# Expert tiles of 256 rows, a float32r first layer, and the second layer dealt out behind the first layer's banks

## The edit

Tiles grow from 128 to 256 rows, and there are 23 of them. Of each operand of the first layer a float32r part and a rounding remainder are formed (`ws`, `xt`), and the first layer is five float32r products for each chunk of 128 hidden units. A tile's W1 is no longer held in SBUF: it is loaded from memory for every tile into one of two buffers. The second layer stays float32. Its twelve products of a tile are issued in three groups of four, behind the second, fourth and sixth chunk of the next tile's first layer, and the transposes of the tile after that come behind them. The bias moves into the Gelu instruction. The embedding's reciprocal root is computed by ScalarE (square root) and VectorE (reciprocal and one step of refinement) in place of GpSimd. The diff cut to its core:

```diff
--- before.py
+++ after.py
@@ -24,9 +24,10 @@
 EXPERTS, F0 = 8, 768
 DL = D + EXPERTS
 FC = F0 // P
-TILES = TOK // P + EXPERTS - 1
-ROOM = TOK + P
-SLOTS = EXPERTS * ROOM + TILES * P
+TT = 2 * P
+TILES = TOK // TT + EXPERTS - 1
+ROOM = TOK + TT
+SLOTS = EXPERTS * ROOM + TT
...
@@ -177,6 +178,8 @@
             with nc.sbuf_tensor("wz_b", [P, WZ], F32, side="right") as k.raw_b:
                 pass
             k.wz_low = both.enter_context(nc.sbuf_tensor("wz_low", [P, WZ], F32R, side="right"))
+            k.we_split = left.enter_context(nc.sbuf_tensor("expert_w1_split", [P, 2, 3, F0], F32R))
+            k.x_split = left.enter_context(nc.sbuf_tensor("expert_rows_split", [P, 2, 4, TT], F32R))
             experts(nc, k, A)
         k.rd = region("router_rows", SEQS * RD).take(SEQS, RD)
         attend(nc, k, A, both)
@@ -257,29 +260,18 @@
                     sp.dma_start(dst, src).then_inc(k.small_in, 16)
...
             pool.wait_ge(ids_in, 16)
             pool.wait_ge(k.started, 2)
 
-            for s in range(SEQS + GS):
-                if s < SEQS:
-                    wait(pool, tok_dma[s % 4], 16 * (s // 4))
-                    pool.indirect_dma_start(tok[:, s, :], None, A["wte"],
-                                            bass.IndirectOffsetOnAxis(k.ids[:, s:s + 1].bitcast(U32), 0)
-                                            ).then_inc(tok_dma[s % 4], 16)
-                g = (s + 1) // GS - 2
-                if (s + 1) % GS == 0 and g >= 0:
-                    c = slice(GS * (g % 2), GS * (g % 2) + GS)
-                    pool.wait_ge(aggr, GS * (g + 1))
-                    wait(pool, normed, GS * (g - 1))
-                    pool.tensor_tensor(ve[:, c], mv[:, c, 1], k.eps.to_broadcast([P, GS]), ALU.add
-                                       ).then_inc(eps_in, 1)
-                    pool.wait_ge(eps_in, g + 1)
-                    pool.tensor_tensor(rs[:, c], ve[:, c], k.half_neg.to_broadcast([P, GS]), ALU.pow
-                                       ).then_inc(rstd, 1)
+            for s in range(SEQS):
+                wait(pool, tok_dma[s % 4], 16 * (s // 4))
+                pool.indirect_dma_start(tok[:, s, :], None, A["wte"],
+                                        bass.IndirectOffsetOnAxis(k.ids[:, s:s + 1].bitcast(U32), 0)
+                                        ).then_inc(tok_dma[s % 4], 16)
 
         @block.vector
         def _(dve):
@@ -302,9 +294,20 @@
                     wait(dve, aggr, t - 7)
                     dve.sem_inc(k.paced)
                     dve.bn_stats(st[:, j, :], tok[:, t, :]).then_inc(stats, 1)
+                if s >= 0 and s % GS == 0:
+                    g = s // GS
+                    c = slice(GS * (g % 2), GS * (g % 2) + GS)
+                    dve.wait_ge(root, g + 1)
+                    dve.reciprocal(rs[:, c], sd[:, c]).then_inc(rstd, 1)
+                    dve.wait_ge(rstd, 4 * g + 1)
+                    dve.scalar_tensor_tensor(nt, mv[:, c, 1], k.eps, rs[:, c], ALU.add, ALU.mult).then_inc(rstd, 1)
+                    dve.wait_ge(rstd, 4 * g + 2)
+                    dve.scalar_tensor_tensor(nt, nt, k.half_neg, rs[:, c], ALU.mult, ALU.mult).then_inc(rstd, 1)
+                    dve.wait_ge(rstd, 4 * g + 3)
+                    dve.scalar_tensor_tensor(rs[:, c], nt, 1.5, rs[:, c], ALU.add, ALU.mult).then_inc(rstd, 1)
                 if s >= 0:
                     r = s % 8
-                    dve.wait_ge(rstd, s // GS + 1)
+                    dve.wait_ge(rstd, 4 * (s // GS + 1))
                     wait(dve, products, s - 3)
                     dve.tensor_scalar(nrm[:, r % 4, 0:D], tok[:, s, :], mv[:, r, 0:1], rs[:, r:r + 1],
                                       ALU.subtract, ALU.mult).then_inc(normed, 1)
...
@@ -587,10 +603,27 @@
     shift = w.take(4)
     chosen, ranked, sorting = sem("b_chosen"), sem("b_ranked"), sem("b_sorting")
...
+    def load_rows(eng, row, r):
+
+        rows = k.sorted_x[bass.ds(row, TT), :].rearrange("(p a) d -> p a d", a=2)
+        eng.dma_start(k.xr[:, r, :, 0:D], rows).then_inc(k.x_dma[r], 16)
+        eng.dma_start(k.xr[:, r, :, D:2 * P], rows[:, :, DA:D]).then_inc(k.x_dma[r], 16)
+
+    def load_weights(eng, e, r):
+
+        eng.dma_start(k.raw[:, r, 0, :], A["w1a_e"][:, e, :]).then_inc(k.raw_dma[r], 16)
+        for half in range(2):
+            eng.dma_start(k.raw[DB * half:DB * (half + 1), r, 1, 0:F0], A["w1b_e"][:, e, :]).then_inc(k.raw_dma[r], 16)
+
+    k.load_rows, k.load_weights = load_rows, load_weights
+    route_sync, route_scalar, route_vector = routing(k, load_weights)
...
@@ -839,36 +868,36 @@
 def experts(nc, k, A):
 
 
-
     t_ = k.turned.again()
-    xr, xt = t_.take(3, D), t_.take(3, 2, P)
-    ht, yr = t_.take(3, FC, P), t_.take(3, D)
-    w1a, w1b = t_.take(F0), t_.take(F0)
-    b2 = k.b2
+    xr, xt = t_.take(2, 2, 2 * P), k.x_split
+    ht, yr = t_.take(2, FC, TT), t_.take(2, 2, D)
+    raw, ws, b1, b2 = k.raw, k.we_split, k.b1_now, k.b2
     bank, sem = k.bank, k.sem
-    x_dma = k.x_dma
-    y_dma = [sem(f"y_dma{i}") for i in range(3)]
-    ones_set, split = sem("c_ones"), sem("c_split")
-    t_in, t_out, u_in, gelued = sem("c_t_in"), sem("c_t_out"), sem("c_u_in"), sem("c_gelued")
-    w1a_set, w1b_set = sem("c_w1a_set"), sem("c_w1b_set")
-    w_in, y_ready = sem("c_w_in"), sem("c_y_ready")
-    HALF = F0 // 2
+    x_dma, raw_dma = k.x_dma, k.raw_dma
+    y_dma = [sem(f"y_dma{i}") for i in range(2)]
+    split = sem("c_split")
+    t_in, x_high, x_low, u_in, gelued = (sem("c_" + n) for n in ("t_in", "x_high", "x_low", "u_in", "gelued"))
+    w_high, w_low, o_in, y_ready = (sem("c_" + n) for n in ("w_high", "w_low", "o_in", "y_ready"))
+    AH, BH, AL, BL = range(4)
+    BANKS = FC // 2
     bound = dict(min_val=0, max_val=EXPERTS - 1)
 
-    def slots(eng, t):
-
-        row = eng.value_load(k.tile_row[0:1, bass.ds(t, 1)], min_val=0, max_val=SLOTS - P)
-        return bass.ds(row, P)
+    def expert(eng, t):
+
+        return eng.value_load(k.tile_expert[0:1, bass.ds(t, 1)], **bound)
 
     with nc.Block(no_gpsimd_drain=True) as block:
         @block.sync
         def _(sp):
-            for t, j, b in steps(sp, TILES, 1, 3):
-                if live(t, 0, TILES, 3):
-                    here = slots(sp, t)
-                    wait(sp, t_in, t - 2)
-                    sp.dma_start(xr[:, j, :], k.sorted_x[here, :]).then_inc(x_dma[j], 16)
-                if isinstance(t, int) and t == 2:
+            for t, j, b in steps(sp, TILES, 1, 2):
+                if live(t, 0, TILES, 2):
+                    e = expert(sp, t)
+                    wait(sp, w_low, 2 * t - 2)
+                    k.load_weights(sp, e, j)
+                    row = sp.value_load(k.tile_row[0:1, bass.ds(t, 1)], min_val=0, max_val=SLOTS - TT)
+                    wait(sp, t_in, t - 1)
+                    k.load_rows(sp, row, j)
+                if isinstance(t, int) and t == 3:
 
                     sp.dma_start(k.raw_a[:, :], A["wz"][0:DA]).then_inc(k.wz_in, 16)
                     sp.dma_start(k.raw_b[0:DB, :], A["wz"][DA:D]).then_inc(k.wz_in, 16)
@@ -889,80 +918,104 @@
 
         @block.tensor
         def _(pe):
-            for t, j, b in steps(pe, TILES, 2, 3):
+            products = [(a, c) for a in range(2) for c in range(FC)]
+
+            def down(s, r, e, third):
+
+                for a, c in products[4 * third:4 * third + 4]:
+                    mm = pe.matmul(bank[4 + r][:, D * a:D * (a + 1)], ht[:, r, c, P * a:P * (a + 1)],
+                                   k.w2e[:, e, c, :], start=(c == 0), stop=(c == FC - 1))
+                if third == 2:
+                    mm.then_inc(o_in, 1)
+
+            for t, j, b in steps(pe, TILES, 2, 2):
+                if live(t, 2, TILES):
+                    e = expert(pe, t - 2)
                 if live(t, 1, TILES):
-                    s, r = t - 1, (j - 1) % 3
-                    pe.wait_ge(t_out, 2 * s + 2)
-                    pe.wait_ge(w1a_set, s + 1)
-                    pe.wait_ge(w1b_set, s + 1)
+                    s, r = t - 1, (j - 1) % 2
+                    pe.wait_ge(w_low, 2 * s + 2)
+                    pe.wait_ge(x_low, s + 1)
                     for c in range(FC):
-                        q, m = c // 3, slice(P * c, P * (c + 1))
-                        o = bank[q][:, P * (c % 3):P * (c % 3 + 1)]
-                        if c % 3 == 0:
-                            wait(pe, gelued, 2 * s - 1 + q)
-                        pe.matmul(o, w1a[:, m], xt[:, r, 0, :], start=True, stop=False)
-                        mm = pe.matmul(o, w1b[0:DB1, m], xt[0:DB1, r, 1, :], start=False, stop=True)
-                        if c % 3 == 2:
+                        m = slice(P * c, P * (c + 1))
+                        o = bank[c // 2][:, TT * (c % 2):TT * (c % 2 + 1)]
+                        if c % 2 == 0:
+                            wait(pe, gelued, BANKS * (s - 1) + c // 2 + 1)
```

(176 more changed lines are left out.)

8 lines of the change are left out of this document (4 added, 4 removed).

## The program it belongs to

```python
def _L0_ffn_ref(x, Ws, bs, W1, b1, W2, b2):
    ...
    logits = xt @ Ws + bs
    probs = jax.nn.softmax(logits, axis=-1)
    routes = jnp.argmax(probs, axis=-1)
    prob_max = jnp.max(probs, axis=-1)
    h = jax.nn.gelu(jnp.einsum('td,edf->etf', xt, W1) + b1[:, None, :], approximate=False)
    y = jnp.einsum('etf,efd->etd', h, W2) + b2[:, None, :]
    out = jnp.take_along_axis(y, routes[None, :, None], axis=0)[0]
    out = out * prob_max[:, None]
    return out.reshape(b, s, d)
...
h = _L0_tok_ref(x, L0_tok_wte, L0_tok_W_proj, L0_tok_ln_w, L0_tok_ln_b, L0_tok_W_val, L0_tok_W_out, L0_tok_trace0)
h = h + _L0_attn_ref(_layernorm(h, axis=-1), L0_attn_W_qkv, L0_attn_b_qkv)
h = h + _L0_ffn_ref(_layernorm(h, axis=-1), L0_ffn_Ws, L0_ffn_bs, L0_ffn_W1, L0_ffn_b1, L0_ffn_W2, L0_ffn_b2)
h = h + _L1_attn_ref(_layernorm(h, axis=-1), L1_attn_Wqk, L1_attn_Wvk)
h = h + _L1_ffn_ref(_layernorm(h, axis=-1), ...)
```

## Baseline

| what | value |
|---|---|
| time, median of 3 runs | 1075.84 us (1073.66 to 1079.19) |
| time of the profiled execution | 1072.15 us |
| its span | 1070.3 us |
| TensorE busy | 979.4 us (92%) |
| VectorE busy | 637.1 us (60%) |
| ScalarE busy | 592.5 us (55%) |
| GpSimd busy | 233.0 us (22%) |
| TensorE busy from 300 to 350 us, in the expert stage | 50.00 of 50.00 us |
| granted TensorE clock there | 1.00 |

### Its profile

How to read it: one execution, slowest core, us unless ns; L and a number is a source line. 1 busy time by engine, 2 the same in 40 slices (tenths; PEclk the granted TensorE clock), 3 DMA queues, 4 the chain that set the end, 5 groups by cost and what they waited for, 6 DMA issues and landing times. The chain is left out here.

```text
span 1070.3 us, 24628 instructions
## 1 busy us (share of the span) xinstructions
PE 979.4 (92%) x7410; PEld 890.4 (83%) x7411; DVE 637.1 (60%) x1693; ACT 592.5 (55%) x2079; POOL 233.0 (22%) x423
## 2 busy tenths in 40 slices
PE   7789999458999999599999999999999999679998
PEld 6678988357999998588898988889888888559997
DVE  4424666614111111577778787887787787577675
ACT  2324444232343433378677777777777777575562
POOL 6713456726000000426211111111111110200000
PEclk9989999778999999799999999999999999879999
DMA  6559201260111110011000000000000000000001
GB/s 180 148 183 329 71 28 56 75 166 28 42 41 42 40 41 26 26 28 53 16 2 0 0 0 0 0 0 0 0 0 0 0 1 2 1 1 30 27 27 37
DMA packets 37372, 46.69 MB, mean 44 GB/s; under 512 B 5220, under 2 KB 33086, under 8 KB 36546
## 3 DMA queue, kind: packets, MB, share of 16 engines
q1 hardware_dynamic: 25362, 31.27, 9.7%
q0 software_dynamic: 4608, 9.44, 3.2%
q10 hardware_dynamic: 7344, 5.25, 1.6%
HBM read 28.11 MB, written 14.75 MB: 40 GB/s over the span
## 5 line engine op out<-in xcount | busy, mean ns | idle before, releaser
L1190 ACT ACTIVATE wz_a<-bank,attend_free 128x128 f32<-128x128 f32 x512 | 181.0, 366 | 112.8 <-DVE attend_free L1314 111.2
L1314 DVE TENSOR_REDUCE attend_free<-bank 128x4 f32<-128x512 f32 x128 | 88.1, 690 | 48.7 <-PE bank L1108 44.6
L1118 PE MATMUL bank<-tokens_turned,wz_high_and_b 128*128 128x256 f32 x384 | 108.2, 282 | 0.9 <-DVE tokens_turned L1353 0.9
L1120 PE MATMUL bank<-tokens_turned,wz_low 128*128 128x256 f32 x384 | 108.7, 283 | 0.0
L1119 PE MATMUL bank<-tokens_turned,wz_high_and_b 128*128 128x256 f32 x384 | 108.1, 281 | 0.0
L1121 PE MATMUL bank<-tokens_turned,wz_high_and_b 128*128 128x256 f32 x384 | 107.8, 281 | 0.0
L1122 PE MATMUL bank<-tokens_turned,wz_high_and_b 128*128 128x256 f32 x384 | 107.1, 279 | 0.0
L1190 ACT ACTIVATION_READ_ACCUMULATOR wz_a<-bank,attend_free 128x1 f32 x512 | 104.3, 204 | 0.0
L933 ACT ACTIVATE turned<-bank 128x384 f32<-128x384 f32 x78 | 37.3, 490 | 119.5 <-PE bank L904 119.5
L903 PE MATMUL bank<-turned 128*128 128x128 f32 x468 | 93.7, 282 | 8.1 <-issue 5.0
L1074 POOL TENSOR_TENSOR attend_free<-attend_free,keep 128x1 f32<-128x1 f32 x64 | 12.5, 196 | 380.7 <-DVE attend_free L1247 380.7
(11 more groups left out here) (308 smaller groups left out, 2695.5 us busy)
## 6 DMA issues: line engine op xcount, KB each, us to landing
wide<-in_w_e SPq DMA_DIRECT2D x4, 1152.0 KB
sorted_x<-wide SPq DMA_DIRECT2D x1, 3744.0 KB, 13.7
turned<-sorted_x SPq DMA_DIRECT2D x39, 96.0 KB, 1.9
sorted_y<-turned ACTq DMA_DIRECT2D x39, 96.0 KB, 1.6
wide<-in_w_e SPq DMA_DIRECT2D x4, 768.0 KB
out<-forward_free SPq DMA_DIRECT2D x32, 96.0 KB, 1.6
keep<-rows SPq DMA_DIRECT2D x16, 189.0 KB
wz_a<-in_wz SPq DMA_DIRECT2D x1, 1632.0 KB, 7.2
```

Of the source, the lines that this page charges most:

```text
L1118: pe.matmul(o, wz[:, 0, m], src[:, AH, :], start=True, stop=False)
L1120: pe.matmul(o, wz_low[:, m], src[:, AH, :], start=False, stop=False)
L1190: ins = act.activation(probs[:, par, a, :], bank[i][:, S * p:S * (p + 1)], ACT.Exp, bias=neg[:, par, a:a + 1], accum_out=sums[:, par, a:a ...
L1314: dve.tensor_reduce(neg[:, par, HP * odd:HP * (odd + 1)], bank[odd][:, :].rearrange("p (a b) -> p a b", a=HP), X, ALU.max, negate=True).th ...
```

## Expected

TensorE was taken to bound the expert stage, the gathers the embedding. 1075.8 - 8 (TensorE work) + 37 (exposed wait) + 3 (first split, last second layer) - 8 (embedding) = 1100 us, range 1086 to 1113.

## Timing with the edit

Change in run time: +2.8%.

| | before | after |
|---|---|---|
| time, median | 1074.75 us (1072.84 to 1079.19) | 1103.99 us (1100.91 to 1106.34) |
| ratio | | 1.0276, 95% interval 1.0249 to 1.0304 |
| time of the profiled execution | 1072.15 us | 1106.34 us |
| its span | 1070.3 us | 1104.5 us |
| TensorE busy | 979.4 us (92%) | 985.7 us (89%) |

The account below looks back on a forecast made before the run.

Parts of the forecast that it names:

- a wait that the new order of TensorE's program exposes: Expert stage: the next first layer waits for x_low after the transposes, 1.6 us a tile, 37 us over 23 tiles.
- TensorE's own work in a tile: Expert stage: 3.5 first layer, 3.9 second layer, 0.45 transposes, 7.85 us a tile; 181 us in all, 8 less.
- the longer first split: Expert stage: a longer first split and last second layer together cost about 3 us.
- The step that failed outright: Stages behind the experts, second attention included: the forecast sum has no term for any change there.
- The embedding: Embedding stage: GpSimd's power operation, 1.04 us, 8 times, leaves the queue issuing the gathers; about 8 us may go.
- all the rest: Expert stage apart from the wait: 8 us less TensorE work, plus 3 for first split and last second layer; 5 off.

## Looking back

### Why the prediction was right, and which of its terms were off

The kernel took 1103.99 us where 1100 us was forecast (1086 to 1113), 29.2 us over the kernel before.

**The main cause: a wait that the new order of TensorE's program exposes.** The forecast held that, with a tile's second layer spent inside the next tile's first layer and the transposes last, TensorE would wait in every tile for ScalarE's rounding and VectorE's subtraction of the transposed rows, 1.6 us a tile and 37 us in all. The trace shows 1.49 and 1.59 us of idle time in turn before a tile's first product, in tiles of 9.67 and 9.77 us. With the transposes moved ahead of the last two chunks of the first layer and of the last four second-layer products, and nothing else changed but the place of the copies behind them, the tile takes 7.92 us and the kernel 1068.94 us, 35.0 less. With the second layer moved whole behind the transposes it is 7.93 us and 1070.01 us, 34.0 less. Dealing the second layer out in thirds costs nothing by itself; that it left nothing to stand between the transposes and the products that need them cost about 35 us.

**TensorE's own work in a tile.** Forecast 7.85 us, measured 7.92 to 7.93 with the wait hidden. The forecast made of this 8 us less over the stage, as 39 tiles of 4.85 us are 189 us and 23 of 7.85 are 181. With the second layer moved whole behind the transposes, the stage from its first product to the first one of the second attention takes 209.9 us, for 215.9 in the kernel before: 6 us are there. With the transposes moved ahead it is 213.3 us, as one tile and the next cost 13 us too much. But the start of the stage gives it back. The term that was mis-sized is the longer first split, put together with the last second layer at 3 us: from the last scatter to the first expert product it takes 15.1 us and not 8.6, 6.5 us more. The first rows' loads are asked for 6.5 us after the last scatter and not 3.1, behind six weight loads in the same queue, then land later, and then wait for a longer split. That the weight loads delay them is read from the order in the queue; no run took it apart. So with the wait hidden the kernel still stands 7.5 us over the kernel that has the new embedding alone (1068.94 against 1061.48), of which the placement described next is about 5.

In the changed kernel, VectorE's split of the weights also met GpSimd's long subtraction of the attention weights: 7.75 us for an instruction of 0.95, then a granted clock of 0.50 for some 4 us, about 6 us of the stage. That the two subtractions lie together is in the trace; it was not taken apart by a run. The kernel before had a stall at the same GpSimd work, so not all 6 us are a difference between the two.

**The step that failed outright: the forecast took every stage behind the experts as unchanged.** The second attention, whose code is untouched, took 507.8 us for 500.1. The smaller tile count shortened one tensor by 64 bytes and moved those laid out behind it, and with the moving operand 64 bytes off a multiple of 128 the 256-column float32r products there start every 0.1200 us and not, in four lines of five, every 0.117. With 16 unused columns put back and no instruction changed, the pace was 0.117 again, that stage took 503.3 us, and the kernel 1098.86. So the placement is worth 4.5 us of the stage in these traces, and 5.1 of the kernel by medians whose ranges overlap; the other 3.2 of the stage's 7.7 us have no cause shown.

**The embedding.** Forecast 8 us back, since GpSimd's power operation stood in the queue of the gathers. With that part alone on the kernel before it measured 12.2 us back (1061.48 beside 1073.72 us). The last gather starts 8 us earlier, as forecast, and these 8 us reach the second attention whole. The other 4 us were not forecast; 2.6 of them stand in the trace in the feed-forward, which ran at a granted clock of 0.98 and not 0.95, so they may be no work saved at all.

So the measured sum is 35 for the wait, 5 for the placement, 12 off for the embedding, and about 1 for all the rest; the forecast was 37, 0, 8 off, and 5 off. Its misses are 2 us too much for the wait, 5 and 6 too little for the placement and the rest, and 4 too little gained in the embedding; with their signs (-2 + 5 + 6 - 4) they sum to 5 us, and the kernel before measured 1 us less over all its runs than the 1075.84 us that the forecast started from: 1104 for 1100. That the total came this near is in part luck: 11 us too little cost was forecast in two terms, and 6 us too much time in two others.

### What to carry to other kernels

When work is moved to fill one gap, look for what it had filled where it stood: write down, for each step of the bottleneck engine, which instruction stands between a producer's signal and its first use, and how long the copies of the other engines in between take. The cure may be one move of the producer (here four transposes, 35 us) and need not give up the new order. Change sizes of shared buffers with care: 64 bytes fewer in one tensor moved those laid out behind it, and a stage that was not touched lost 1% (4.5 us of 507.8).

### What the runs showed of the hardware

The pace of a 256-column float32r product changed with the memory layout: with the moving operand `tokens_turned` at byte 92032 of each partition, a multiple of 128, products whose weights lie in `wz_high_and_b` start every 0.117 us and those from `wz_low` every 0.120; with it at byte 91968, 64 off, all start every 0.120 us, at a granted clock of 1.00 in both. The weights' addresses are the same in both. Only these two places were measured. The 512-column products of the same stage changed by less than 0.007 us from start to start, some up and some down. Why the products from `wz_low` keep 0.120 us in both, and whether the two operands' places count together, was not taken apart.

A change between float32 and float32r products costs nothing that the tile shows: 7.92 us where the second layer stands in three groups between float32r products, and 7.93 us where it stands in one.

The same work takes a few us more or less with the granted clock. Linear attention, from its first product to the last scatter, took 138.3 and 138.4 us in the two traces with a mean clock of 0.95, 140.9 to 141.0 us in the three with 0.93, and 143.8 us in the one with 0.90. A difference of 3 to 5 us between two medians is of this size.
